# Graph attention over 8192 nodes: where the first shift, the feature loads, the scaling of the values and a maximum over partitions are done

**Profiler page.** The page is one execution under the profiler, slowest core; times in us unless marked ns, Lnnn a source line. Parts: engine busy times, 40 slices in busy tenths (PEclk is TensorE's granted clock), DMA queues, the critical chain, the costliest instruction groups (busy, mean ns, idle before and its releaser), DMA issues. The chain is left out here.

```text
span 5039.1 us, 80987 instructions
## 1 busy us (share of the span) xinstructions
PE 4772.5 (95%) x25172; PEld 2381.3 (47%) x25172; DVE 4275.7 (85%) x3135; ACT 4025.3 (80%) x6846; POOL 2888.0 (57%) x3471
## 2 busy tenths in 40 slices
PE   6699999999999999999999999399999999999998
PEld 5122222222222222222222222288888888888887
DVE  5799999999999999999999999377777777777775
ACT  3688888888888898889889888477777777777775
POOL 0789999899899899899899988100000000000001
PEclk9899999999999999999999999699999999999999
DMA  8765555556455555555555543698888888888883
GB/s 205 125 111 98 105 101 109 96 101 114 90 108 107 95 109 102 97 109 98 106 101 105 109 93 72 122 194 163 165 161 154 165 162 162 162 164 165 159 159 63
DMA packets 616538, 628.47 MB, mean 125 GB/s; under 512 B 27648, under 2 KB 603776, under 8 KB 616064
## 3 DMA queue, kind: packets, MB, share of 16 engines
q1 hardware_dynamic: 616064, 622.60, 65.6%
HBM read 605.55 MB, written 16.92 MB: 124 GB/s over the span
## 5 line engine op out<-in xcount | busy, mean ns | idle before, releaser
L783 DVE SCALAR_TENSOR_TENSOR l_W<-l_W,l_gT 128x2048 f32<-128x2048 f32 x1024 | 2286.8, 2268 | 27.9 <-ACT l_W L908 19.7
L1018 PE MATMUL l_acc<-l_W,V 128*64 128x512 f32 x8192 | 1954.1, 608 | 114.9 <-DVE l_W L783 46.5
L1313 PE MATMUL l_acc<-l_x,l_w 128*128 128x257 f32 x8192 | 1782.1, 381 | 45.0 <-DMA l_x<-x_dram 35.1
L1313 PEld LDWEIGHTS l_acc<-l_x,l_w 128*128 128x128 f32 x8192 | 1559.0, 190 | 268.1 <-issue 37.6
L835 POOL TENSOR_SCALAR l_W<-l_ab,fac_t 128x512 f32<-128x512 f32 x2048 | 1386.5, 694 | 123.2 <-PE l_den L1025 118.8
L908 ACT ACTIVATE l_W<-l_ab,fac_t 128x512 f32<-128x512 f32 x2048 | 1316.4, 710 | 160.1 <-PE l_den L1025 157.4
L1018 PEld LDWEIGHTS l_acc<-l_W,V 128*64 128x64 f32 x8192 | 522.2, 137 | 1485.6 <-issue 832.5
L841 POOL TENSOR_TENSOR adj_ring<-adj_ring,l_shown 128x1024 f32<-128x1024 f32 x512 | 1099.1, 2147 | 91.6 <-ACT adj_ring L920 91.6
L1276 ACT ACTIVATE l_w<-l_at,neg_bound,hv 128x512 f32<-128x512 f32 x1024 | 777.7, 806 | 465.5 <-PE l_acc L1313 452.3
L1214 DVE SCALAR_TENSOR_TENSOR l_w<-l_at,l_w 128x1024 f32<-128x1024 f32 x512 | 624.4, 1219 | 455.4 <-ACT l_w L1276 454.3
L1025 PE MATMUL l_den<-l_W,fac_z 128*32 128x512 f32 x8192 | 984.7, 598 | 0.0
(11 more groups left out here) (115 smaller groups left out, 1206.4 us busy)
## 6 DMA issues: line engine op xcount, KB each, us to landing
adj_ring<-in_adj_dram SPq DMA_DIRECT2D x1024, 512.0 KB, 9.0
f_first<-in_adj_dram SPq DMA_DIRECT2D x32, 512.0 KB, 7.3
l_ab<-a_dram SPq DMA_DIRECT2D x64, 256.0 KB, 6.1
f_x_in<-in_x_dram SPq DMA_DIRECT2D x64, 128.0 KB, 4.5
E<-in_x_dram SPq DMA_DIRECT2D x64, 128.0 KB, 10.7
x_dram<-l_y SPq DMA_DIRECT2D x64, 128.0 KB, 1.8
l_x<-x_dram SPq DMA_DIRECT2D x16, 512.0 KB, 16.1
l_xn<-x_dram SPq DMA_DIRECT2D x16, 512.0 KB, 11.3
```

The source lines that it names most:

```text
L783: dve.scalar_tensor_tensor(out=w, in0=w, scalar=1.0, in1=g.unsqueeze(1).to_broadcast([P, H, SUP]), op0=ALU.max, op1=ALU.mult).then_inc(w_m ...
L1018: last = pe.matmul(acc[h // 2][half, :], V[:, c, h, :], W[:, c % WR, h, :], start=(c == 0), stop=(c == T - 1))
L1313: mm = pe.matmul(acc[b][it][:, 0:D + 1], w[:, g % RING, h * SUP + it * P:h * SUP + (it + 1) * P], X1[:, c, :], start=(c == 0), stop=(c == ...
```

**Timings so far.**

| | before |
|---|---|
| median of 3 timed runs (lowest, highest) | 5037.66 us (5030.51, 5038.61) |
| the profiled execution | 5041.02 us, span 5039.1 us |
| busy share of the span | PE 95%, DVE 85%, ACT 80%, POOL 57% |
| first load of the projection | at 13.79 us |
| first instruction of the factors part | at 123.61 us |
| first instruction of layer 0 | at 157.58 us |
| first product of layer 0 | at 170.60 us |
| 86 to 98 us (projection): busy, DMA | PE 9.38, DVE 7.42, ACT 4.79 us; DMA share 0.91, 245 GB/s |
| 200 to 300 us (layer 0): busy, DMA | PE 98.73, DVE 98.30, ACT 83.34, POOL 86.12 us; DMA share 0.65, 117 GB/s |
| one weighing, DVE, 128x2048, line 783 | 2268 ns, x1024 |
| one maximum, DVE, 128x1024, line 203 | 1.21 us |
| one scaling of eight tiles of V (line 568): DVE; POOL | 2.28 us; 3.61 and 13.51 us |
| one mask, POOL, 128x1024, line 841 | 2147 ns, x512 |

**Computes.**

```python
def reference(x, adj, W, a, H_v):                  # x 8192x256, adj 8192x8192, about 0.4% nonzero, float32
    # layer 0, H = 4 heads of 64
    Wh = (x @ W).reshape(n, H, D)
    e_i = einsum('nhd,hd->nh', Wh, a[:, :D]); e_j = einsum('nhd,hd->nh', Wh, a[:, D:])
    e = leaky_relu(e_i[:, None, :] + e_j[None, :, :], 0.2) + adj[:, :, None]
    e = where(adj == 0, -inf, e)
    o = einsum('ijh,jhd->ihd', softmax(e, axis=1), Wh).reshape(n, H * D)
    x = layernorm(x + elu(o))
    # layer 1
    logits = where(adj != 0, adj * (x @ H_v)[None, :], min)
    return layernorm(x + softmax(logits, axis=1) @ x)
```

**Modification.** The maximum of the first block is replaced by the maximum of the first three windows of that block, which are loaded into the ring during the projection, each after the reloads of x of one or two iterations, and reduced on VectorE after the last tile of each of the last three iterations (128 x 4096 each). Both halves of the first iteration's x are loaded in setup, the first before the eight small loads of `a` and the second after them. The maximum over the partitions is taken by a transpose, a maximum, a product with a diagonal and a sum over rows on TensorE. The exponentials are made in another order. V is scaled in layer 0, eight tiles to an instruction: four on VectorE between its first turn and the first column, three on VectorE at columns 12, 20 and 28, and the last one on GpSimd ahead of its first column; TensorE waits for each at its columns. V's scaling leaves the factors part, and the loads of windows leave the factors part and the start of layer 0.

```diff
@@ -68,12 +71,14 @@
             for c in range(KC):
                 sp.dma_start(sh.wx[:, c, 0:D], W[c * P:(c + 1) * P, :]).then_inc(w_loaded, 16)
             sp.dma_start(sh.hv[:, :], hv.rearrange("d o -> o d").to_broadcast([P, D])).then_inc(hv_loaded, 16)
+            load_features(sp, X, x, parts, 0, 0)
             sp.wait_ge(ab_zero, 1)
             for h in range(H):
                 c, p0 = h * DH // P, h * DH % P
                 for side in range(2):
                     sp.dma_start(ab[p0:p0 + DH, c, side * H + h:side * H + h + 1],
                                  a[h:h + 1, side * DH:(side + 1) * DH].rearrange("o d -> d o")).then_inc(a_loaded, 16)
+            load_features(sp, X, x, parts, 0, 1)
             sp.wait_ge(a_loaded, 16 * 2 * H)
             sp.wait_ge(w_loaded, 16 * KC)
             sp.wait_ge(hv_loaded, 16)
...
+class Features:
+    def __init__(self, nc, ctx, path):
+        self.x = ctx.enter_context(nc.sbuf_tensor(path + "x_in", [P, 2, XB, D], F32))
+        self.loaded = [ctx.enter_context(nc.semaphore(f"{path}x_loaded{k}")) for k in range(2)]
+def load_features(sp, X, x, parts, first_tile, k):
+    rows = P // parts
+    for q in range(parts):
+        sp.dma_start(X.x[q * rows:(q + 1) * rows, k, :, :],
+                     x[bass.ds((first_tile + k * XB) * rows + q * (N // parts), XB * rows), :].rearrange("(t p) d -> p t d", p=rows)
+                     ).then_inc(X.loaded[k], 16)
...
         @block.sync
         def _(sp):
-            def load_first(u, it):
-                sp.wait_ge(first_read, u * IT + (it + 1))
-                sp.dma_start(first[:, it, :], adj[it * P:(it + 1) * P, bass.ds(u * QX, QX)]).then_inc(first_loaded[it], 16)
-            with sp.Fori(0, T // U) as u:
+            def refill(u):
                 for k in range(2):
-                    if adj is not None:
-                        load_first(u, 2 * k)
                     sp.wait_ge(x_used, u * 2 + (k + 1))
-                    for q in range(parts):
-                        rows = P // parts
-                        sp.dma_start(X[q * rows:(q + 1) * rows, k, :, :],
-                                     x[bass.ds((u * U + k * XB) * rows + q * QW, XB * rows), :].rearrange("(t p) d -> p t d", p=rows)
-                                     ).then_inc(x_loaded[k], 16)
-                    if adj is not None:
-                        load_first(u, 2 * k + 1)
+                    load_features(sp, X, x, parts, u * U, k)
+            for u in range(1, 3):
+                refill(u)
+                if adj is not None:
+                    load_window(sp, R, adj, 0, u - 1, R.loaded0)
+            refill(3)
+            if adj is not None:
+                load_window(sp, R, adj, 0, 2, R.loaded0)
+            with sp.Fori(4, T // U) as u:
+                refill(u)
...
@@ -167,11 +175,11 @@
             def transpose_x(u, b):
                 if b % XB == 0:
-                    pe.wait_ge(x_loaded[b // XB], u * (16 * parts) + 16 * parts)
+                    pe.wait_ge(X.loaded[b // XB], u * (16 * parts) + 16 * parts)
                 pe.wait_ge(xt_copied, u * U + (b + 1))
                 for c in range(KC):
                     last = pe.transpose(ps_x[b % 2][:, c * P:(c + 1) * P],
-                                        X[:, b // XB, b % XB, c * P:(c + 1) * P], sh.ident[:, :])
+                                        X.x[:, b // XB, b % XB, c * P:(c + 1) * P], sh.ident[:, :])
                 last.then_inc(xt_made, 1)
                 if b % XB == XB - 1:
                     pe.drain().then_inc(x_used, 1)
...
         def _(dve):
-            dve.sem_inc(xt_copied, 2)
-            if adj is not None:
-                dve.sem_inc(first_read, IT)
-            with dve.Fori(0, T // U) as u:
+            def copy_xt(u):
                 for b in range(U):
                     dve.wait_ge(xt_made, u * U + (b + 1))
                     dve.tensor_copy(xt[:, b % 2, :], ps_x[b % 2][:, :]).then_inc(xt_copied, 1)
-                    if adj is not None and b % 2 == 1:
-                        it = b // 2
-                        dve.wait_ge(first_loaded[it], u * 16 + 16)
-                        dve.reduce_max(part[:, it:it + 1], first[:, it, :], AX.X).then_inc(first_read, 1)
-                if adj is not None:
-                    dve.drain()
-                    dve.tensor_copy(first_max[:, bass.ds(u, 1), :].squeeze(1), part[:, :])
-                    dve.drain()
+            dve.sem_inc(xt_copied, 2)
+            if adj is None:
+                with dve.Fori(0, T // U) as u:
+                    copy_xt(u)
+            else:
+                for u in range(T // U):
+                    copy_xt(u)
+                    if u >= T // U - RING + 1:
+                        k = u - (T // U - RING + 1)
+                        dve.wait_ge(R.loaded0[k], 16 * Q)
+                        dve.reduce_max(first_max[:, k:k + 1], R.win[:, k, :, :].rearrange("p b j -> p (b j)"), AX.X)
         @block.scalar
...
@@ -549,66 +560,67 @@
                      ).then_inc(loaded[w % RING], 16)
...
-def factors(nc, sh, F, R, V, adj):
+def factors(nc, sh, F, R, adj):
...
+        M = H + 1
+        part_max = ctx.enter_context(nc.sbuf_tensor("f_part_max", [P, M], F32))
+        spread = ctx.enter_context(nc.sbuf_tensor("f_spread", [M, M], F32))
+        most = ctx.enter_context(nc.sbuf_tensor("f_most", [M, 1], F32))
+        ones = ctx.enter_context(nc.sbuf_tensor("f_ones", [M, P], F32))
         rows = ctx.enter_context(nc.sbuf_tensor("f_rows", [T, H, P], F32))
         ps = ctx.enter_context(nc.psum_tensor("f_ps", [T, H, P], F32))
-        part_made, emax_made, shifted, exp_made = sem("f_part"), sem("f_emax_made"), sem("f_shift"), sem("f_exp")
-        rows_made, rows_copied, rows_stored, v_scaled = sem("f_rows_made"), sem("f_rows_copied"), sem("f_rows_stored"), sem("f_v")
+        ps_max = ctx.enter_context(nc.psum_tensor("f_ps_max", [M, P], F32))
+        emax = ctx.enter_context(nc.psum_tensor("f_emax", [P, M], F32))
+        part_made, part_turned, spread_made, emax_made = sem("f_part"), sem("f_part_turned"), sem("f_spread_made"), sem("f_emax_made")
+        shifted, exp_made = sem("f_shift"), sem("f_exp")
+        rows_made, rows_copied, rows_stored = sem("f_rows_made"), sem("f_rows_copied"), sem("f_rows_stored")
         block = ctx.enter_context(nc.Block())
-        def scale_v(eng, tiles):
-            for t0 in tiles:
-                eng.tensor_tensor(out=V[:, t0:t0 + 8, :, :].rearrange("p t h d -> p (t h) d"),
-                                  in0=V[:, t0:t0 + 8, :, :].rearrange("p t h d -> p (t h) d"),
-                                  in1=F.z[:, t0:t0 + 8, :].rearrange("p t h -> p (t h)").unsqueeze(2).to_broadcast([P, 8 * H, DH]),
-                                  op=ALU.mult).then_inc(v_scaled, 1)
         @block.vector
         def _(dve):
             dve.tensor_reduce(part_max[:, 0:H], sh.E[:, :, H:2 * H].rearrange("p t h -> p h t"), AX.X, ALU.max)
-            dve.tensor_reduce(part_max[:, H:H + 1], F.first_max[:, :, :].rearrange("p u t -> p (u t)"), AX.X, ALU.max)
+            dve.tensor_reduce(part_max[:, H:M], F.first_max[:, :], AX.X, ALU.max)
             dve.drain().then_inc(part_made, 1)
+            dve.memset(ones[:, :], 1.0)
+            dve.memset(F.sums[:, :], 0.0)
+            dve.wait_ge(part_turned, 1)
+            dve.reduce_max(most[:, :], ps_max[:, :], AX.X)
+            dve.drain()
+            dve.tensor_scalar(spread[:, :], sh.ident[0:M, 0:M], most[:, 0:1], None, ALU.mult).then_inc(spread_made, 1)
             dve.wait_ge(emax_made, 1)
-            dve.memset(F.sums[:, :], 0.0)
-            dve.tensor_scalar(F.nm[:, :], emax[:, H:H + 1], 0.0, -1.0, ALU.max, ALU.mult)
             over = emax[:, 0:H].unsqueeze(1).to_broadcast([P, T, H])
-            dve.tensor_tensor(out=F.t[:, :, :], in0=sh.E[:, :, H:2 * H], in1=over, op=ALU.subtract)
             dve.tensor_tensor(out=F.a[:, :, :], in0=sh.E[:, :, 0:H], in1=over, op=ALU.add).then_inc(shifted, 1)
+            dve.tensor_tensor(out=F.t[:, :, :], in0=sh.E[:, :, H:2 * H], in1=over, op=ALU.subtract).then_inc(shifted, 1)
+            dve.tensor_scalar(F.nm[:, :], emax[:, H:M], 0.0, -1.0, ALU.max, ALU.mult)
             dve.wait_ge(rows_made, 1)
             dve.tensor_copy(rows[:, :, :], ps[:, :, :]).then_inc(rows_copied, 1)
-            scale_v(dve, range(0, T * 3 // 4, 8))
-        @block.gpsimd
-        def _(pool):
-            pool.wait_ge(part_made, 1)
-            pool.partition_all_reduce(emax[:, :], part_max[:, :], P, bass.bass_isa.ReduceOp.max).then_inc(emax_made, 1)
-            pool.wait_ge(exp_made, 1)
-            scale_v(pool, range(T * 3 // 4, T, 8))
         @block.scalar
         def _(act):
             act.wait_ge(shifted, 1)
+            act.activation(F.a[:, :, :], F.a[:, :, :], ACT.Exp, scale=1.0 - SLOPE).then_inc(exp_made, 1)
+            act.wait_ge(shifted, 2)
```

(99 more changed lines are left out.)

**Effect.** Slower: a run takes 0.61% more time than it did.

The changed kernel took 5067.99 us (median of 4 runs, 5066.52 to 5069.83); the kernel before it, beside these, took 5038.14 us (5030.51 to 5041.95). The ratio is 1.0061, with a 95% interval of 1.0044 to 1.0079: slower by 30 us, where 16 us less was forecast. The profiled execution of the changed kernel took 5069.83 us, its span is 5068.1 us.

The account below looks back on a forecast made before the run. The prediction took the 170 us before layer 0's full swing as a serial chain whose savings reach the end: 4 + 22 - 8 - 4 = 14 us less, about 2 more from fewer load collisions, giving 5022 us, range 5009 to 5031.

Parts of the forecast that it names:

- the first one: Whole kernel: the change acts only on the 170 us before layer 0 is in full swing, all in series there.
- The rest of the forecast: Before layer 0's full swing: 4 + 22 - 8 - 4 = 14 us less, about 2 more from fewer load collisions: 5022 us.
- Projection: Projection: earlier start 5 us and faster iterations 8 us, against 12 us of delays; net 1 us less, taken as 4.
- the delay by the window loads: Projection: the window loads delay a reload of x by about 1.5 us, three times.
- Factors part: Factors part: maximum over partitions from 8.8 us to about 2, scaling gone; from 34 to about 12 us, 22 less.
- First weighing: Layer 0's start: first weighing at about 19 us after the part's start in place of 10.7, 8 us more.
- a collision of the two engines' scalings: Layer 0's start: GpSimd's scaling ends only after VectorE's four (9.1 us), and its first column follows.
- The three later scalings: Layer 0: they cost VectorE 6.8 us where it is 98% busy; the ring of six hides part, 4 us more.
- About 2 us for fewer collisions of loads: Layer 0's start: loads collide less there, about 2 us less.
- some 14 us of gain in the factors part: Factors part: the scaling that lay between the stored factors, about 143 us, and 157.1 us goes.
- a way to be slower: Projection stalled 25 us in place of 12, layer 0 delayed 25 in place of 12: about 5046 us; chance of slower 0.03.

**Why the prediction was wrong.**

**The main cause of the outcome was in no term of the forecast: the change moved the code of layer 0's loop on VectorE.** The step that failed is the first one, that the change acts only on the 170 us before layer 0 is in full swing. It put the blocks after the first at nothing, and gave no reason but that their source is the same. The loop's 309 VectorE instructions now lie behind 303 others in place of 261. In the trace VectorE then stands still for 4.1 us each of the 13 times that the loop jumps back, TensorE waits for it (3.87 us at one such edge), and the queue of code shows 65 packets of 8192 bytes more, five for each of the 13 jumps. Blocks 1 to 13 take 32.8 us longer. With 42 instructions that do nothing added to the kernel before, in a stretch where VectorE is idle, and nothing of the change, the kernel took 5066.9 us, as the changed kernel does (5068.0); with 128 of them it took 5039.0, as without any (5039.6). With 86 of them in the changed kernel it took 5041.0. So the place of the loop in the code costs about 27 us (5068.0 against 5041.0, and 5066.9 against 5039.6), and of the loss measured, 30 us with an interval of 22 to 40, nothing else can be told from zero.

In the traces it is 30 to 33 us and not 13 x 4.1 = 53 because five of the edges had such a stall before. They come after blocks 3, 5, 7, 9 and 11, where ScalarE and GpSimd, whose loops go over two blocks at a time, jump back. I take them for the same stall on ScalarE (its loop has 742 instructions). The trace of the kernel before bears this out: in front of these five edges, and of no other, a packet of 8192 bytes of the same queue starts while ScalarE stands idle (at 908.58 us at one of them, 2.3 us before ScalarE goes on; at VectorE's stalls it is 2.6 us). No run moved ScalarE's loop. At these edges both stalls run at the same time.

The Trainium skill, page "Runtime: NRT & Kernel Launch", section "Instruction fetch mechanics", says that an engine's instruction memory is a small FIFO filled in blocks, one after the other, and that a taken branch whose target is no longer in it stalls for a fetch. The trace agrees, at 4.1 us for a stall. That section of the Trainium skill gives blocks of 16 KiB for every engine; the packets here are of 8192 bytes on the queue that grew and of 16384 on the other. Why just this place stalls is not shown. If 8192 bytes are 128 instructions, an estimate from the 256 instructions to 16 KiB that the same section of the Trainium skill gives, a loop of 309 touches three or four such pieces, by where it begins; but behind 261 and behind 303 instructions it would touch three both times, unless code that I did not count lies ahead. Shown is only that in the kernel before, shifts of 0 and 128 instructions were harmless and 42 was not, and that in the changed kernel 86 more made the stall go. How many pieces the engine holds was not measured.

**The rest of the forecast, 16 us less, was wrong too, though less so.** With the place of the loop put back by the 86 idle instructions, the change is worth nothing that can be measured: ratio 1.0004 (0.9994 to 1.0013). Term by term, from one trace of the changed kernel and one of the kernel before:

- *Projection, forecast 4 us less, measured 3.1 us more* (the next part's first work on VectorE at 126.71 us against 123.64). The first transpose came 6.2 us earlier (14.35 against 20.60; forecast 5). An undisturbed iteration took 10.9 us (forecast 11.1). The maxima took 4.41 us each (forecast 4.8); the first held the copies up by 2.1 us (13.0 us for an iteration in place of 10.9), near the forecast of 2.5, and the last lengthened the end of the part, from 3.3 to 5.1 us behind the last transpose. The mis-sized term is the delay by the window loads, forecast at 1.5 us for each of three. With 2 MB ahead of the next reloads of x, iterations took 16.0, 15.5 and 15.5 us: about 4.8 us each. With the loop in its place and the same bytes sent as quarters between the reloads, the last transpose ended 16.8 us earlier and the kernel took 5024.9 us in place of 5041.0. The forecast had not asked what stands in front of what. The 3.1 us themselves are uncertain: in two more traces of the kernel before, with idle instructions added in setup and nothing else, the last transpose ended 2.9 and 9.7 us earlier than in the one used here.
- *Factors part, forecast 22 us less, measured 24.2* (from 34.0 to 9.8 us). The maximum over partitions on TensorE took 1.7 us from its transpose at 127.47 to the end of the sum at 129.12, forecast 2.
- *First weighing, forecast 8 us later after the part's start, measured 9.5* (20.2 against 10.7 us). The forecast saw a collision of the two engines' scalings, rightly, but had GpSimd as the loser: its scaling was to end only after VectorE's four, and its first column to set the time. In the trace GpSimd's scaling took 5.67 us and ended at 148.68, 7 us before VectorE's last. VectorE's four took 13.48 us in place of 9.1 (3.04 and 5.70 us for the first two, beside GpSimd's, in place of 2.28). From its first turn at 140.99 us to the weighing VectorE waited for nothing, so its own chain set the time. GpSimd's first column took 7.53 us in place of 1.36 and was done at 156.19, half a us before the weighing. The Trainium skill, page "GPSIMD Engine Reference", section "Specifications", says that GpSimd shares its ways to SBUF with VectorE and contends with VectorE's instructions that have two inputs in SBUF. The trace agrees: the scaling reads V and its factors from SBUF; beside the weighing, which reads one side from PSUM, the same two instructions take 1.36 us.
- *The three later scalings, forecast 4 us, measured 7.5* (block 0 took 192.8 us in place of 185.3). They took 3.40, 2.37 and 2.39 us of VectorE, 8.2 in sum where 6.8 was forecast, and the ring of six tiles hid almost none of it.
- *About 2 us for fewer collisions of loads*: nothing in the traces answers to it.

These terms give 3.1 - 24.2 + 9.5 + 7.5 = 4.1 us less, and the shift of the loop 33 more: 29, the difference of the two spans. The forecast gave the move of the scalings some 14 us of gain in the factors part, against 12 us of loss in layer 0. With them put back into the factors part the kernel took 5035.6 us against 5041.0: the first weighing came 3.5 us later, and block 0 was 7.4 us shorter. Work that was moved off a serial stretch went onto VectorE, which set the time of the first weighing and sets the pace of block 0.

The forecast named a way to be slower, by stalls in the projection and by late scalings. Both were there and used up most of the gains, but they are not what made the kernel slower.

**What to carry to other kernels.**

Code that is written out ahead of a long loop moves the loop. When a change makes a kernel slower in blocks that it does not touch, cut the trace at the blocks' starts, look at the edges for idle time that nothing ended, and count the packets of the code queues; a run with some idle instructions added ahead of the loop then shows whether its place is the cause. A load put beside others is judged by what it stands in front of: break a lump into pieces no larger than the slack of the loads behind it, here 512 KB in place of 2 MB. Work that leaves a serial stretch is only gained if it goes where its new engine has slack.

**What the runs showed that I had not expected.**

- 42 idle instructions made a kernel of 5039.6 us slower by 27 us, and 86 made one of 5068.0 us faster by 27 us.
- VectorE's stall at a back edge is 4.1 us (4.11, 4.14), with five packets of 8192 bytes for each jump.
- The waits in the projection went with a lower clock. The mean granted clock was 0.72 of full speed in the stretch from 38 to 50 us, in which TensorE waited 4.88 us for x, and 0.85 and 0.87 in the next two, parts of them at 1.2 GHz in place of 2.4; with the quarters it was 1.00 in all of them.
- The projection of the kernel before differed by up to 10 us from trace to trace (last transpose at 110.7, 117.5 and 120.4 us); this is open.
- In the three traces of the changed kernel with the loop back in its place, some block edges were 1.3 to 1.5 us longer (190.2 to 190.8 us in place of 189.0); this is open.
